# Scores for the maxima dealt out between key scores, with two wide causal tiles first; result transposes ahead of the value products; the values' bias added in columns

## What was changed

The queries x keys units get a new order: two wide causal tiles first, then cross attention, then the narrow causal tiles. Their matmuls go out in halves of one head, spread between the key scores of a step, and the last half of a pass falls into the next pass. `o_to_rows` moves ahead of `times_values` and `normalize` ahead of the maxima of its step; the transpose of the maxima moves from step 1 to step 0, and `project_out` and `router` move to later steps. ScalarE copies the projected values where VectorE added their bias; the sum of both biases is loaded in columns and added when the transposed result is copied (`yt0`, `yt1`). Two hunks that only declare the two small tiles and two semaphores are left out.

```diff
@@ -338,18 +341,19 @@
                 return (B_BANK + h if h < 2 else A_BANK + h - 2), 4
             return B_BANK + h % 2, 2
 
+        A_ORDER = [(0, 2), (0, 3), (1, 0), (1, 1), (1, 2), (1, 3), (0, 1), (0, 0)]
+
         def a_unit(k):
 
-            y, r = (1, k) if k < 8 else (0, k - 8)
-            qt, pair = r // 2, r % 2
-            return y, qt, pair, (SEQ if y else P * (qt + 1))
-
-
-
-
-        JOBS = [("max", 0), ("prev", "y"), ("prev", "yt0"), ("prev", "yt1"), ("prev", "z0"), ("y", 0, 1), ("prev", "z1"),
+            y, qt = A_ORDER[k // 2]
+            return y, qt, k % 2, (SEQ if y else P * (qt + 1))
+
+
+
+
+        JOBS = [("max", 0), ("prev", "y"), ("prev", "yt0"), ("prev", "yt1"), ("y", 0, 1), ("prev", "z0"), ("prev", "z1"),
                 ("max", 1), ("y", 0, 0), ("y", 1, 1),
-                ("max", 2), ("y", 1, 0), ("prev", "rt0"), ("prev", "rt1"), ("prev", "logits"), ("y", 2, 1),
+                ("max", 2), ("y", 1, 0), ("prev", "rt0"), ("prev", "rt1"), ("y", 2, 1), ("prev", "logits"),
                 ("max", 3), ("y", 2, 0), ("y", 3, 1)]
         PREV_JOBS = [j for j in JOBS if j[0] == "prev"]
 
@@ -486,6 +490,9 @@
             act.dma_start(wproj[:, 2], w_proj[:, 2]).then_inc(proj_in[2], 16)
             act.dma_start(wcross, w_cross).then_inc(proj_in[4], 16)
             act.dma_start(wp_sb[:], w_out).then_inc(late_in, 16)
+            act.dma_start(value_biases[:], row_params[0:2 * DM].rearrange("(t k p) -> p t k", t=2, k=KT),
+                          allow_slow_non_contiguous=True).then_inc(
+                value_biases_in, 16)
             act.dma_start(wg_sb[:], Wg.rearrange("(k p) n -> p k n", p=P)).then_inc(late_in, 16)
             for s, n in ((exp_done, EXP0), (o_copied, OC0), (xT_ready, XT0), (hT_ready, HT0)):
                 act.sem_inc(s, n)
@@ -515,6 +522,9 @@
                     if last and i == 3:
                         high_rows(0, 0, 0)
                     if kind == "value":
+                        act.wait_ge(mm_done, len(OUTPUTS) * b + i + 1)
+                        act.copy(V[:, b, 1 - t, 2 * half:2 * half + 2, :].rearrange("p t c -> p (t c)"),
+                                 ps[:, MM_BANK + (len(OUTPUTS) * b + i) % MM_RING]).then_inc(value_ready, 1)
                         continue
                     s = NSPLIT * b + n
                     r = s % SPLIT_RING
@@ -573,8 +583,12 @@
 
                 act.wait_ge(misc_ready, MR0 + job(b, "prev", name) + 1)
                 k = int(name[-1])
-                to = YT if name[:2] == "yt" else xTs[b - 1]
-                act.copy(to[:, k], ps[:, 0 if b == BATCH and k else MISC_BANK]).then_inc(misc_free, 1)
+                bank = ps[:, 0 if b == BATCH and k else MISC_BANK]
+                if name[:2] == "yt":
+                    act.wait_ge(value_bias_ready, 1)
+                    act.activation(YT[:, k], bank, ACT.Identity, bias=value_bias[:, k:k + 1]).then_inc(misc_free, 1)
+                else:
+                    act.copy(xTs[b - 1][:, k], bank).then_inc(misc_free, 1)
 
             def router_exp(b):
                 act.wait_ge(misc_ready, MR0 + job(b, "prev", "logits") + 1)
@@ -593,11 +607,11 @@
                             exponentials(b, g, v, lambda: copy_o(b, g, 1))
                         else:
                             exponentials(b, g, v)
-                        if v == 1 and not (last and g == G - 1):
+                        if v == 0 and not (last and g == G - 1):
                             high_rows(b, G * b + g + 1, (g + 1) % 2, "max", g)
                         if not first and v in (3, 4) and g in (0, 2):
                             columns_out(b, ("yt" if g == 0 else "rt") + str(v - 3))
-                        if not first and (g, v) == (2, 5):
+                        if not first and (g, v) == (2, 7):
                             router_exp(b)
 
             attention_batch(0, True, False)
@@ -684,7 +698,7 @@
                                       ALU.subtract, ALU.mult).then_inc(xn_ready, 1)
 
             def projections_batch(b, last):
-                n = m = 0
+                n = 0
                 for i, (kind, t, half) in enumerate(OUTPUTS):
                     if i == 2 and not last:
                         first_stats(b + 1)
@@ -696,13 +710,7 @@
                         unit_max(b - 2, b - 2, k)
                     bank = ps[:, MM_BANK + (len(OUTPUTS) * b + i) % MM_RING]
                     if kind == "value":
-                        dve.wait_ge(mm_done, len(OUTPUTS) * b + i + 1)
-                        if b == 0 and m == 0:
-                            dve.wait_ge(row_params_in, 16)
-                        dve.tensor_tensor(V[:, b, 1 - t, 2 * half:2 * half + 2, :],
-                                          bank.rearrange("p (t c) -> p t c", t=2),
-                                          rowb[:, t:t + 1].to_broadcast([P, 2, DM]), ALU.add).then_inc(value_ready, 1)
-                        m += 1
+                        continue
                     else:
                         s = NSPLIT * b + n
                         dve.wait_ge(split_high, s + 1)
@@ -784,19 +792,19 @@
             def attention_batch(b, first, last):
                 for g in range(G):
                     for v in range(8):
-                        if not (last and g >= 2):
-                            unit_max(G * b + g + 2, g % 2, 2 * v)
-                            unit_max(G * b + g + 2, g % 2, 2 * v + 1)
-                        if v == 1 and not (last and g == G - 1):
-                            middle_rows(G * b + g + 1, (g + 1) % 2)
                         if v == 2 and g > 0:
                             normalize(G * b + g - 1, 0, job(b, "y", g - 1, 0))
                         elif v == 2 and not first:
                             normalize(G * b - 1, 0, job(b, "prev", "y"))
                         if v == 6:
                             normalize(G * b + g, 1, job(b, "y", g, 1))
-                        if not first and g == 0 and v in (5, 7):
-                            residual(b, (v - 5) // 2)
+                        if not (last and g >= 2):
+                            unit_max(G * b + g + 2, g % 2, 2 * v)
+                            unit_max(G * b + g + 2, g % 2, 2 * v + 1)
+                        if v == 0 and not (last and g == G - 1):
+                            middle_rows(G * b + g + 1, (g + 1) % 2)
+                        if not first and g == 0 and v in (6, 7):
+                            residual(b, v - 6)
                         if not first and (g, v) == (1, 3):
                             second_stats(b)
                         if not first and g == 2 and v < 2:
@@ -807,6 +815,8 @@
             dve.wait_ge(bias_in, 16)
             for b in range(BATCH):
                 projections_batch(b, b == BATCH - 1)
+            dve.wait_ge(value_biases_in, 16)
+            dve.tensor_tensor(value_bias[:], value_biases[:, 0], value_biases[:, 1], ALU.add).then_inc(value_bias_ready, 1)
             dve.wait_ge(tanh_ready, 1)
             dve.tensor_scalar(tbp[:], rowb[:, 2], tanh_g[:, 0:1], None, ALU.mult).then_inc(tbp_ready, 1)
 
@@ -1188,18 +1198,20 @@
 
 
 
-            def score_unit(u, b, g, k):
+            def score_unit(u, b, g, k, heads=(0, 1)):
 
                 y, qt, pair, keys = a_unit(k)
-                pe.wait_ge(a_maxed, AMAX0 + 16 * u + k - 1)
+                if heads[0] == 0:
+                    pe.wait_ge(a_maxed, AMAX0 + 16 * u + k - 1)
                 slot = A_BANK + 2 * (k % 2)
-                for s in range(2):
+                for s in heads:
                     h = 2 * pair + s
                     mm = pe.matmul(ps[:, slot + s, 0:keys], stk[0:ROWS, g, 2 * y, h, P * qt:P * qt + P],
                                    stk[0:ROWS, g, 2 * y + 1, h, 0:keys], start=True, stop=bool(y))
                     if not y:
                         mm = pe.matmul(ps[:, slot + s, keys - P:keys], ident_b[:], causal_b[:], start=False, stop=True)
-                mm.then_inc(a_scores, 1)
+                if heads[-1] == 1:
+                    mm.then_inc(a_scores, 1)
 
             def key_scores(b, g, v, h):
 
@@ -1299,10 +1311,18 @@
                     for v in range(8):
 
                         key_scores(b, g, v, 0)
-                        if not (last and g >= 2):
-                            score_unit(G * b + g + 2, ahead_b, ahead_g, 2 * v)
+                        if v == 0 and (g or not first) and not (last and g >= 3):
+                            score_unit(G * b + g + 1, b + (g + 1) // G, (g + 1) % G, 15, (1,))
+                        elif v and not (last and g >= 2):
+                            score_unit(G * b + g + 2, ahead_b, ahead_g, 2 * v - 1, (1,))
                         key_scores(b, g, v, 1)
 
+                        if v == 2 and g > 0:
+                            o_to_rows(G * b + g - 1, 0, job(b, "y", g - 1, 0))
+                        elif v == 2 and not first:
```

(25 more changed lines are left out.)

## The program it belongs to

```python
x = x + tanh(g_xattn) * xattn(layernorm(x), ctx)
x = x + tanh(g_ffn) * ffn(layernorm(x))        # 1 shared + 8 routed experts (top 2), hidden 512

def xattn(x, cross_input):                     # 16 heads of 16
    q, k, v = heads(x @ Wq + bq), heads(x @ Wk + bk), heads(x @ Wv + bv)
    att = where(causal, q @ k.T * scale, -inf)
    y = softmax(att) @ v
    qc, kc, vc = heads(x @ Wcq + bcq), heads(cross_input @ Wck + bck), heads(cross_input @ Wcv + bcv)
    y = y + softmax(qc @ kc.T * scale) @ vc    # not causal, 512 keys
    return merge_heads(y) @ Wp + bp
```

## The kernel as it stood

| | before |
|---|---|
| time, median of 3 | 817.92 us (816.37 to 820.21) |
| the profiled execution: its time, and its span | 816.5 us, 814.8 us |
| granted TensorE clock, share of full speed | 0.995 |
| busy: TensorE, weight loads | 771.0 us (95%), 393.4 us (48%) |
| busy: VectorE | 436.7 us (54%) |
| busy: ScalarE | 393.9 us (48%) |
| busy: GpSimd | 236.9 us (29%) |
| chain that ended last | PE 79%, DVE 8%, ACT 4%, issue 4% |

### Profiler output for the unedited kernel

One profiled execution on the slowest core, in us unless ns is written; L12 is line 12 of the kernel. 1 busy time (PEld: TensorE's weight loads), 2 busy tenths in 40 slices (PEclk: granted clock), 3 DMA queues, 4 the chain that ended last, 5 costly groups with the idle time before them and its releaser, 6 DMA issues.

```text
span 814.8 us, 12284 instructions
## 1 busy us (share of the span) xinstructions
PE 771.0 (95%) x4012; PEld 393.4 (48%) x4013; DVE 436.7 (54%) x653; ACT 393.9 (48%) x815; POOL 236.9 (29%) x277
## 2 busy tenths in 40 slices
PE   3998989999999999999999999999999999999993
PEld 2554533333443434344353336556666666666662
DVE  1669897777788776887767115733222222222220
ACT  1443257677767766776767961110233333333331
POOL 2785451311122121222113230374122222222322
PEclk9999999999999999999999999999999999999997
DMA  8477563444422344332230026395132323232221
GB/s 239 149 219 208 150 197 103 100 99 99 106 64 56 81 99 106 100 81 74 69 83 3 9 86 225 111 326 186 37 45 45 45 45 45 46 44 47 41 44 19
DMA packets 58031, 80.06 MB, mean 98 GB/s; under 512 B 8192, under 2 KB 44800, under 8 KB 57984
## 3 DMA queue, kind: packets, MB, share of 16 engines
q1 hardware_dynamic: 49408, 68.13, 30.7%
q0 software_dynamic: 7152, 9.34, 7.2%
q10 hardware_dynamic: 1424, 1.98, 1.0%
HBM read 49.86 MB, written 29.56 MB: 97 GB/s over the span
## 4 chain that ended last, share of the span: by engine, by line
PE 79%; DVE 8%; ACT 4%; issue 4%; POOL 2%; DMA 2%; POOLq 0%; DVEq 0%; ACTq 0%
PE ps L1366 17%; PE ps L1232 12%; PE ps L1216 12%; PE ps L1380 8%; PE ps L1198 7%; PE ps L1391 7%; DVE maxes L731 5%; PE ps L1400 3%; ACT arena L555 3%; PE ps L1173 3%; PE ps L1373 2%; PE ps L1270 2%; PE ps L1246 1%; PE ps L1201 1%; PE ps L1355 1%
## 5 line engine op out<-in xcount | busy, mean ns | idle before, releaser
L555 ACT ACTIVATE arena<-ps 128x512 f32<-128x512 f32 (+3 forms) x512 | 252.1, 520 | 97.0 <-PE ps L1216 90.3
L731 DVE TENSOR_REDUCE maxes<-ps 128x2 f32<-128x1024 f32 (+3 forms) x256 | 255.0, 1022 | 73.3 <-PE ps L1201 59.2
L1216 PE MATMUL ps<-arena 98*128 98x512 bf16 (+3 forms) x512 | 168.6, 344 | 8.8 <-ACT arena L555 4.0
L1366 PE MATMUL ps<-arena 128*128 x312 | 147.2, 595 | 0.0
L1198 PE MATMUL ps<-arena 96*128 96x512 bf16 (+3 forms) x512 | 139.3, 340 | 4.7 <-DVE maxes L731 3.8
L1216 PEld LDWEIGHTS ps<-arena 98*128 98x128 bf16 x512 | 48.3, 97 | 152.1 <-ACT arena L555 128.7
L1232 PE MATMUL ps<-arena 128*32 128x512 f32 (+3 forms) x1024 | 115.9, 524 | 2.6 <-issue 1.2
L1107 POOL DMA_INDIRECT out<-arena x39 | 60.6, 1554 | 183.7 <-ACT arena L647 180.6
L892 DVE SCALAR_TENSOR_TENSOR arena<-arena,ps 128x512 f32<-128x512 f32 x39 | 26.8, 688 | 138.7 <-ACT arena L636 138.7
L1053 POOL TENSOR_SCALAR_AFFINE_SELECT arena<-arena 128x512 f32<-128x512 f32 x64 | 40.8, 637 | 155.6 <-ACT arena L555 155.6
L1366 PEld LDWEIGHTS ps<-arena 128*128 128x128 f32 x312 | 55.6, 190 | 41.7 <-issue 40.2
(11 more groups left out here) (142 smaller groups left out, 729.4 us busy)
## 6 DMA issues: line engine op xcount, KB each, us to landing
stacks<-arena SPq DMA_DIRECT2D x32, 384.0 KB, 2.7
arena<-stacks SPq DMA_DIRECT2D x64, 192.0 KB, 3.6
arena<-in_We SPq DMA_DIRECT2D x24, 512.0 KB, 8.3
arena<-stacks SPq DMA_DIRECT2D x64, 128.0 KB, 3.6
arena<-routed_rows SPq DMA_DIRECT2D x39, 129.0 KB, 2.1
arena<-stacks SPq DMA_DIRECT2D x64, 64.0 KB, 3.8
routed_rows<-pad SPq DMA_DIRECT2D x9, 387.0 KB, 4.8
xall<-in_x SPq DMA_DIRECT2D x4, 512.0 KB, 9.1
```

Of the source, the lines that this page charges most:

```text
L555: act.activation(prob[:, v % 4, h, q0:SEQ], ps[:, b_bank(b, g, h)[0], q0:SEQ], ACT.Exp, scale=SCALE).then_inc(exp_done, 1)
L731: dve.tensor_reduce(maxes[:, r, y, 2 * pair:2 * pair + 2, qt], ps[:, slot:slot + 2, 0:keys], AX, ALU.max).then_inc(a_maxed, 1)
L1216: pe.matmul(ps[:, bank, q0:SEQ], stk[0:STACKED, g, 2 * y + 1, h, P * j:P * j + P], stk[0:STACKED, g, 2 * y, h, q0:SEQ], start=True, stop=T ...
L1366: mm = pe.matmul(ps[:, 1 + 2 * m + r % 2], xT[:, r % 2, k], w13[:, e, m, k], start=k == 0, stop=k == KT - 1)
```

## Measured

New time over old: 0.9923, so faster.

The changed kernel took 811.51 us (median of 5, 811.33 to 812.69) beside 816.91 us of the kernel before (median of 5, 816.37 to 820.21): ratio 0.9923, 95% interval 0.9896 to 0.9949, 5.4 us less. The profiled execution took 811.5 us with a span of 809.8 us.

A forecast was written before the change was run, and what follows sets the result against it. Attention was taken as bound step by step by the largest load of TensorE, VectorE or ScalarE, steps 2 to 4 by TensorE. 817.9 - 8 (passes) - 3 (projections) = 807 us, range 797 to 817.

The forecast's parts named there:

- The term for the passes: Attention: largest engine loads per step give 20.1 us per head group before, 19.2 after; 0.6 us credited, 14 groups, 8 us.
- the term for the projections: End of projections: eight value additions of the last two batches leave VectorE, 5.4 us, of which about half shows, 3 us.
- Wide and narrow maxima spread against the exponentials: Attention: VectorE and ScalarE wanted together in steps 0 to 3, VectorE idle in narrow ones; narrow maxima go to 0, 6, 7.
- the 0.65 us for which a weight load sat: Attention, 211.01 us: a weight load that sat 0.65 us, taken as a sign that key scores wait for ScalarE.
- The halves between the key scores: Attention: half units between key scores give an exponential about 0.4 to 0.6 us of other matmuls beside it.
- the strongest way to the other side: Attention: halves end close together, two 1.22 us reductions precede the next half; 0.6 us more per group, 826 us; slower 0.11.
- Result transposes ahead of the value products only reorder TensorE: Attention: moving result transposes ahead of the value products only changes TensorE's order; no saving was set down for it.

## Afterwards

### Why the prediction was right, with one term too large and its cause misread

Terms first. A pass is the work on four heads of one sequence in eight steps; a plain pass carries nothing else, while the first pass of a later batch also has `project_out` (the output projection, twice) and two transposes of Y. A unit is a piece of the scores, for two heads, of which VectorE takes the row maxima; it is wide with 512 keys and narrow with few, and the changed kernel sends out its matmuls in halves of one head. The lengths of passes are read from the starts of the value products in one profiled execution of each kernel.

The forecast was 807 us in a range of 797 to 817, faster; 811.5 us is inside it and on the right side. The number came out right only by the width of that range: 11 us were summed up and the gain is 5.4 us. The term for the passes, 8 us, measured 2.1 us; the term for the projections, 3 us, measured 2.7.

**The main cause.** The gain comes from the new order of the tiles of the maxima together with the move of the value additions off VectorE. With these two alone, units whole and every transpose and job at its old step, the kernel took 811.35 us (one run, span 809.6 us) against 811.51 us for the whole change (span 809.8 us) and 814.8 us span before. The halves of units, the early transposes and the moved jobs add up to nothing: from the first value product to the first matmul of the shared expert the kernel without them takes even 0.4 us less.

| span, and what makes it, us | value additions moved alone | + tile order | whole change |
|---|---|---|---|
| span (814.8 before) | 813.0 | 809.6 | 809.8 |
| first value product (119.33 before) | 117.89 | 116.67 | 116.66 |
| from there to the first shared expert matmul (363.2) | 363.1 | 360.7 | 361.1 |
| plain pass (23.06) | 23.06 | 22.69 | 22.10 |
| first pass of a later batch (25.85) | 25.85 | 25.71 | 27.06 |
| last pass without units (17.90) | 17.90 | 17.90 | 18.97 |

**Wide and narrow maxima spread against the exponentials: right.** The prediction said that VectorE and ScalarE are wanted together in some steps and VectorE idles in the narrow ones. The old order had two maxima over 512 keys in step 7, whose other work is the shortest; the new one has narrow tiles in steps 6 and 7 (the tile in step 0 has 384 keys, so it is not narrow as the prediction had it). From step 6 to 7 and from 7 to the next 0 it took 2.88 and 2.65 us before, and 2.45 and 2.44 us with the tile order; from 0 to 1 and from 4 to 5 it rose by 0.12 and 0.15 us. One sign was misread: of the 0.65 us for which a weight load sat, TensorE's matmuls, which overlap with weight loads, show only 0.15 us, and the waits of its matmuls for the exponentials between 113 and 478 us come to 4.0 us in all (second line: total, times, longest):

```profile
211.02 0.39 PE L1216 MATMUL ps<-arena 98*128 98x512 bf16 x1 [0.15 <-ACT arena L555]
...
PE ps L1216 <- ACT arena L555: 4.0, 21, 0.2
```

The shorter passes are read from starts, not from waits that the profile shows.

**1 us per pass from the loads of the three engines, 0.6 us of it credited, times 14: right for a plain pass, wrong for the rest.** The largest load of each step, summed, gave 20.1 and 19.2 us for a pass. The plain pass went from 23.06 to 22.10 us, so the difference was nearly the true one though both levels were 3 us too low; with the levels so far off, that is in part luck. The step that failed is the multiplication by 14. Only six passes gain 0.96 us or (the earliest) 0.73, two more gain 0.54. The prediction treated a pass with other jobs as a plain one. The three passes with `project_out` lost 1.22 us each, the last one lost 1.08. From the first value product to the first matmul of the shared expert 2.1 us are gained, not 8.

**Why the jobs cost more.** Two `project_out` and two transposes of Y hold TensorE for about 4.4 us before and 4.5 us after (from starts). The kernel before took 25.85 us for such a pass and 23.06 us for a plain one, so 1.6 us of that work was hidden in time in which TensorE's starts stood apart anyway. The changed kernel took 27.06 and 22.10 us: nothing is hidden, and 0.46 us of new waiting for the residual comes on top. Two things changed at once, the tighter pass and the place of the jobs in the two shortest steps. For the router they could be told apart: its pass cost 1.22 us more than a plain one before, 1.98 us in the changed kernel with the router back at its old step, and 2.29 us at its new one. So most of it there is the tighter pass. For `project_out` that split is not shown, since at its old steps it stalled TensorE in another way.

**The halves between the key scores: right only on top of the tile order, and never free.** With the tile order alone a plain pass took 22.69 us; with halves on top, and nearly all transposes and jobs as before, 21.98 us. Halves with the old order took 23.37 us, but that kernel also turned the maxima one step earlier than the kernel before, and its step 0 is 0.7 us longer for it; what halves do to the old order by themselves is not shown. The halves make the second unit of each step complete one step later, so what stands behind it in VectorE's order comes late: with the old places of transposes and jobs the first pass of a batch took 28.95 us (25.71 with whole units) and that kernel 816.0 us. This is the mechanism that the prediction named as the strongest way to the other side (halves that end close together make things wait), though it was placed at the maxima and acts on what follows them.

**"Result transposes ahead of the value products only reorder TensorE": wrong.** With the moved jobs they repair what the halves break: first passes fall from 28.95 to 27.06 us, for 0.12 us more in a plain one. They also cost: with old, whole units and early transposes a plain pass took 23.32 us, against 23.06, and the kernel 829.2 us; and in the two passes without units each of four transposes now waits 0.58 us for ScalarE's copy of the result. This is the kernel after, waits of TensorE from 109 to 478 us (total, times, longest); line 1258 is the transpose, line 1282 `project_out`.

```profile
PE ps L1228 <- ACT arena L565: 5.0, 13, 1.4
PE ps L1209 <- DVE maxes L739: 2.4, 7, 0.7
PE ps L1258 <- ACT arena L580: 2.3, 4, 0.6
PE ps L1282 <- DVE xall L768: 1.4, 3, 0.5
```

**3 us in the projections: right in size, its split not settled.** The first key scores start 3.84 us earlier and the first value product 2.7 us. Moving the value additions alone gave 1.45 us at the first key scores; taking only that move back out of the whole change cost 2.99 us. The tile order, which the units taken during the last two projections also follow, has a part: the five kernels with both start at 108.7 to 110.7 us, the three with the additions moved and the old order at 110.6 to 111.6, the kernel with the order alone at 112.2, the kernel before at 113.1. These starts scatter by up to 2 us between kernels whose code is the same up to there, one trace each, so the shares are rough.

At the hand-over to attention 1.2 us are given back: first key scores to first value product takes 7.43 us instead of 6.26. The value copies that ScalarE now makes just ahead of the first exponentials are not the reason: with the additions moved alone, which has the same copies, it takes 6.27 us. About 1.0 us of it is one instruction of VectorE that took 3.06 us. The kernel with only the jobs put back has the same code up to there, the same instruction took 1.31 us in it, and its hand-over 6.43 us. TensorE's wait of 1.35 us for the first exponentials, seen here in the kernel after, stands in both:

```profile
109.43 0.59 ACT L526 COPY V<-ps 128x512 f32<-128x512 f32 x1 [0.28 <-PE ps L1194]
109.91 0.62 ACT L513 CAST arena<-arena 128x512 bf16<-128x512 f32 x1
110.43 0.20 ACT L553 ACTIVATE tanh_g<-row_sb 128x2 f32<-128x2 f32 x1
110.54 2.15 ACT L565 ACTIVATE arena<-ps 128x512 f32<-128x512 f32 x4
...
111.18 0.39 PE L1228 MATMUL ps<-arena 98*128 98x512 bf16 x1 [1.35 <-ACT arena L565]
```

**What stays open.** The traces differ by 5.0 us at nearly equal clocks (0.995 and 0.994), the medians by 5.4. In a later series 12 of 27 executions of the kernel before were at a mean clock of 0.992 or less and took up to 822.2 us, while all five of the changed kernel were at 0.994; no trace of such an execution of the kernel before was taken, so what lowered the clock there is not shown. The kernel with the tile order alone ran once. What it shows of attention is firm, since the lengths of passes repeat to 0.01 us between traces of the same code; that its whole span equals that of the changed kernel rests on one trace each, whose stretches before attention scatter by up to 2 us.

### What to carry to other kernels

When engines share a pipeline of steps, lay out each step's load on every engine, and put one engine's wide work where the others are light: here one table of tile order, with one kind of work moved to another engine, brought the gain of a much larger change. Before multiplying a saving by the number of passes, subtract the passes that carry other jobs: a tighter loop has less slack to hide them, and finer interleaving delays whatever stands behind the work that was split. Move jobs that share one bank together, or the one left behind can stall the engine. And before a difference in the start-up stretch is given a cause, look how far kernels with the same code there differ.

### What the runs showed of the hardware that was not expected

**VectorE and GpSimd hold each other up.** The same multiplication of 128x256 took 0.98 us before and 3.06 us after. Both engines of the kernel after:

```profile
110.67 3.06 DVE L821 TENSOR_SCALAR tbp<-row_sb,tanh_g 128x256 f32<-128x256 f32 x1 [0.93 <-ACT tanh_g L553]
...
110.68 1.16 POOL L1004 TENSOR_TENSOR arena<-arena 128x512 bf16<-128x512 f32 x1 [0.95 <-ACT arena L513]
111.77 1.81 POOL L1010 MEMSET arena<- 128x2048 f32 x1
```

And of the kernel with only `project_out`, its residual and the router put back, whose code is the same up to there:

```profile
L821 DVE TENSOR_SCALAR tbp<-row_sb,tanh_g x1: 1310/1310/1310, 111.0 to 111.0; 128x256 f32<-128x256 f32 x1
...
111.01 1.16 POOL L1004 TENSOR_TENSOR arena<-arena 128x512 bf16<-128x512 f32 x1 [0.95 <-ACT arena L513]
112.10 1.95 POOL L1010 MEMSET arena<- 128x2048 f32 x1
```

In all ten traces the multiplication ends 0.14 to 0.15 us after the end of a GpSimd instruction. In seven it is the first of the two, and the multiplication takes 1.31 us (0.98 in the kernel before, where it starts 0.32 us after GpSimd's first); in three it is the second, and it takes 2.73 to 3.06 us. So it was held up in the kernel before too. GpSimd pays as well: its second instruction takes 1.95 us where the multiplication comes in between, and 1.81 us where it does not. By the Trainium skill, "SBUF — State Buffer", section "Who interferes with whom", VectorE (in some modes, which `tensor_scalar` can enter) and GpSimd lock a pair of ports that they share, and whoever comes second is blocked for the whole instruction. The trace agrees in that VectorE waits to the end of a GpSimd instruction; why it sometimes lets a second one pass, in the same code, is not shown. In the kernel after it held back the first maxima to 113.71 us, and TensorE waited 0.73 us for one of them. In the kernel with old, whole units and early transposes TensorE waited 2.32 us, and behind that the granted clock averaged 0.57 from 116 to 120 us:

```profile
113.50 0.39 PE L1228 MATMUL ps<-arena 98*128 98x512 bf16 x1
116.22 0.89 PE L1209 MATMUL ps<-arena 96*128 96x512 bf16 x2 [2.32 <-DVE maxes L739]
```

**The clock fell in the middle of dense work, but not every time.** With the jobs back in their old steps TensorE idled 2.54 us from about 218.1 us, and the granted clock then stood at 0.50 for the stretch from 220 to 225 us and averaged 0.83 in the next; that pass took 31.12 us. The same idle stretch came twice more. The second left the clock at 1.00 and the pass took 28.40 us; behind the third the clock averaged 0.83 from 415 to 425 us and the pass took 29.87 us. The Trainium skill, "TensorE: Matmul & The Clock Gate", Part 1, says that the clock is halved or full according to how busy TensorE has recently been; the trace agrees with 0.50 behind the first idle stretch and 1.00 from 230 us, while the three unlike outcomes of one and the same wait are only seen, not explained. A wait in a kernel that is otherwise dense can so cost more than its own length.

The clock also fell with no wait of TensorE just before it, at or within 1.5 us of the end of the router's sixteen matmuls with 8 columns each: three of the six times that these ran in the kernel with the transposes behind the value products and in the one with old, whole units, and never in the other eight traces. In the first of these kernels:

```profile
371.01 1.98 PE L1300 MATMUL ps<-wg_sb,arena 128*128 128x8 f32 x16
...
373.23 0.63 PE L1228 MATMUL ps<-arena 98*128 98x512 bf16 x1
```

The key scores at 373.23 us took 0.63 us instead of 0.38, and that pass took 26.05 us where the one that carries the same jobs a batch earlier took 24.51.
